# Weighted expert outputs scatter-added into one array, and expert weights split ahead, in an attention and mixture-of-experts kernel

## The diff under test

A routed row is 258 values wide: z, the gate weight and the token's number. z is written twice, once per choice, and scattered from its own copy. An expert tile's output is scaled by the row's weight and added by an indirect DMA into `sum_dram`, which already holds z; GpSimd issues these and loads the tiles. Padding rows go to 128 spare rows. The weights of one expert per attention group are split by GpSimd in eight pieces, stored to `w_split`, and loaded in split form by SyncE. beta is added in attention. The stage `combine` becomes the end of the expert stage: it loads the sums in order, normalises and stores. The diff, cut:

```diff
+ROW = D + 2
+PIECE = 512
+PIECES = 2 * WIDE // PIECE
+LOADED = 6 * 16
+RESIDUAL_STEP, BETA_STEP = 4, 5
+SPLIT_STEPS = {0: [0], 1: [1], 2: [2], 4: [3], 5: [4], 6: [5, 6], 7: [7]}
...
+class Ring:     # holds w1_hi, w1_lo, w2_hi, w2_lo, b1, b2, two experts each; attention's weights share the space
+    def load(self, eng, e):
+        r = e % RING
+        at = slice(r * WIDE, r * WIDE + WIDE)
+        eng.dma_start(self.b1[:, r * H:r * H + H], self.b1_src[e:e + 1, :].to_broadcast([P, H])).then_inc(self.came, 16)
+        eng.dma_start(self.b2[:, r * D:r * D + D], self.b2_src[e:e + 1, :].to_broadcast([P, D])).then_inc(self.came, 16)
+        eng.dma_start(self.w1_hi[:, at].bitcast(F32), self.w_split[4 * e + 0]).then_inc(self.came, 16)
...
 # attention, GpSimd
-                for b in range(GB):
-                    last = pool.tensor_scalar(z[:, b, :], x2[:, b, :], rstd[...], shift[...], ALU.mult, ALU.add)
+                for k in range(2):
+                    for b in range(GB):
+                        last = pool.tensor_scalar(z[:, b, k, 0:D], x2[:, b, :], rstd[...], shift[...], ALU.mult, ALU.add)
                 last.then_inc(z_ready, 1)
+                number(g)
...
+            def add_beta(g):
+                pool.wait_ge(z_ready, g + 1)
+                pool.tensor_tensor(x2[:, :, :], x2[:, :, :], beta_all[:, :].unsqueeze(1).to_broadcast([P, GB, D]),
+                                   ALU.add).then_inc(beta_added, 1)
+            def split(g, n):
+                half, at = n // (PIECES // 2), n % (PIECES // 2) * PIECE
+                src = stage[:, half, at:at + PIECE]
+                pool.wait_ge(stage_in[half], g * 16 + 16)
+                if not (is_first(g) and n < 2):
+                    pool.wait_ge(piece_stored[n % 2], g * (PIECES // 2 * 32) + 32 * (n // 2))
...
+                pool.tensor_scalar(piece_hi[:, n % 2, :], src, 1.0, 0.0, ALU.mult, ALU.add).then_inc(piece_step, 1)
+                pool.wait_ge(piece_step, g * PIECES + n + 1)
+                pool.tensor_tensor(piece_lo[:, n % 2, :], src, piece_hi[:, n % 2, :].bitcast(F32), ALU.subtract).then_inc(piece_ready, 1)
...
                 for b, k in picks:
                     pool.indirect_dma_start(
                         out=routed_in, out_offset=bass.IndirectOffsetOnAxis(ap=places[:, b, k:k + 1], axis=0),
-                        in_=z[:, b, :], in_offset=None).then_inc(scattered, 16)
+                        in_=z[:, b, k, :], in_offset=None).then_inc(scattered, 16)
...
 # attention, VectorE: the weights go into the rows ahead of routing_places
-                link(nc.vector.tensor_copy(weights_all[...], p_best[:, :, :]))
+                link(nc.vector.tensor_copy(z[:, :, :, D], p_best[:, :, :]))
...
 # experts, GpSimd (the splits, loads and biases there are gone)
+            def add_rows(s, j):
+                pool.wait_ge(y_ready, s + 2)
...
+                pool.indirect_dma_start(
+                    out=sum_dram, out_offset=bass.IndirectOffsetOnAxis(ap=token[:, j:j + 1], axis=0),
+                    in_=y[:, j, :], in_offset=None, compute_op=ALU.add).then_inc(added, 16)
+            def weigh_bias(s, j):
+                at = from_table(pool, tables.b2_at, s, (RING - 1) * D)
+                pool.wait_ge(h_full, 2 * s + 2)
+                pool.tensor_tensor(b2w[:, j, :], b2_all[:, bass.ds(at, D)], weight[:, j:j + 1].to_broadcast([P, D]),
+                                   ALU.mult).then_inc(b2w_ready, 1)
+            def keep_meta(s, j):
+                pool.wait_ge(rt_full, s + 1)
+                if not (isinstance(s, int) and s < 2):
+                    pool.wait_ge(added, s * 16 - 16)
...
+                pool.tensor_copy(weight[:, j:j + 1], tile[:, j, D:D + 1]).then_inc(meta_ready, 1)
+                pool.tensor_copy(token[:, j:j + 1], tile[:, j, D + 1:D + 2]).then_inc(meta_ready, 1)
+            def load(s, j):
+                row = from_table(pool, tables.x_row, s + 2 if isinstance(s, int) else pool.snap(s + 2), E * REGION)
+                pool.dma_start(tile[:, j, :], routed_in[bass.ds(row, P), :]).then_inc(tile_in[j], 16)
+            def step(s, j):
+                ...
+                    add_rows(s - 2 if fixed else pool.snap(s - 2), j)
+                ...
+                    weigh_bias(s - 1 if fixed else pool.snap(s - 1), 1 - j)
+                ...
+                keep_meta(s, j)
+                pool.wait_ge(meta_ready, 2 * s + 2)
+                if not (fixed and s + 2 >= SLOTS):
+                    load(s, j)
...
 # experts, SyncE
+            for e in range(1, E):
+                if e >= RING:
+                    done = from_table(sp, tables.end_slot, e - RING, SLOTS + 1, 1)
+                    sp.wait_ge(y_ready, done)
+                sp.wait_ge(weights.came, LOADED * e)
+                weights.load(sp, e)
...
+            for g in range(NG):
+                sp.dma_start(x2_all[:, g, :, :], rows_of(x2_dram, g)).then_inc(x2_in, 16)
+            sp.wait_ge(added, 16 * SLOTS)
+            for g in range(NG):
+                sp.dma_start(sum_all[:, g, :, :], rows_of(sum_dram, g)).then_inc(sum_in[g // 2], 16)
...
 # experts, VectorE (places_out and the split of expert 0 are gone)
-                nc.vector.tensor_tensor(y[:, j, :], yo_ps[:, 0:D], b2_all[:, bass.ds(at, D)], ALU.add).then_inc(y_ready, 1)
+                dve.wait_ge(b2w_ready, s + 1)
+                nc.vector.scalar_tensor_tensor(out=y[:, j, :], in0=yo_ps[:, 0:D], scalar=weight[:, j:j + 1], in1=b2w[:, j, :],
+                                               op0=ALU.mult, op1=ALU.add).then_inc(y_ready, 1)
...
+            for i in range(NG // 2):
+                scale(i)          # statistics, aggregate, rsqrt of a pair of groups; ScalarE then normalises
+                if i:
+                    dve.wait_ge(normed, 4 * i - 2)
+                    finish(sum_all[:, 2 * i - 2, :, :], x2_all[:, 2 * i - 2, :, :])    # gamma, residual; GpSimd takes the odd groups
...
-def combine(nc, routed_out, places_all, weights_all, cells, z_all, x2_all, gamma_all, out):
...
-                        pool.indirect_dma_start(
-                            out=y[:, j, b, k, :], out_offset=None, in_=routed_out,
-                            in_offset=bass.IndirectOffsetOnAxis(ap=rows[:, j, b, k:k + 1], axis=0)).then_inc(y_in[j][k], 16)
```

More of the change, by code:

```diff
@@ L163, in build @@
[L163 to L167, removed]
+        tables = Tables(keep)
+        ring = Ring(nc, whole, keep, w_split, b1, b2)
+        attention(nc, x, ctx_in, Wq, Wk, Wv, Wo, bo, Wg, bg, beta, x2_dram, sum_dram, routed_in,
+                  W1, W2, w_split, ident, cells, ring, tables)
@@ new lines, in build, with __init__ @@
+        experts(nc, routed_in, ident, cells, ring, tables, x2_dram, sum_dram, gamma, out)
+class Ring:
+    def __init__(self, nc, whole, keep, w_split, b1, b2):
+        self.w1_hi, self.w1_lo = keep("w1_hi", [P, RING * WIDE], F32R), keep("w1_lo", [P, RING * WIDE], F32R)
+        self.w2_hi, self.w2_lo = keep("w2_hi", [P, RING * WIDE], F32R), keep("w2_lo", [P, RING * WIDE], F32R)
+        self.b1, self.b2 = keep("b1_all", [P, RING * H], F32), keep("b2_all", [P, RING * D], F32)
+        self.came = whole.enter_context(nc.semaphore("expert_in"))
+        self.w_split, self.b1_src, self.b2_src = w_split, b1, b2
+    def load(self, eng, e):
[4 more added lines that the diff above has]
+        eng.dma_start(self.w1_hi[:, at].bitcast(F32), self.w_split[4 * e + 0]).then_inc(self.came, 16)
+        eng.dma_start(self.w1_lo[:, at].bitcast(F32), self.w_split[4 * e + 1]).then_inc(self.came, 16)
+        eng.dma_start(self.w2_hi[:, at].bitcast(F32), self.w_split[4 * e + 2]).then_inc(self.came, 16)
+        eng.dma_start(self.w2_lo[:, at].bitcast(F32), self.w_split[4 * e + 3]).then_inc(self.came, 16)
@@ L361, in next_c, with store_piece @@
                 load_c(g)
-            def turn(g, more=True):
[L364 to L367, removed]
-                if more:
-                    following = g + 2 if isinstance(g, int) else sp.snap(g + 2)
-                    next_x(following)
-                    next_c(following)
+            def store_piece(g, n):
+                sp.wait_ge(piece_ready, g * PIECES + n + 1)
+                at = n % (PIECES // 2) * PIECE
+                for lo, src in enumerate((piece_hi, piece_lo)):
+                    row = g * 4 + 2 * (n // (PIECES // 2)) + lo
+                    to = w_split[bass.ds(row if isinstance(g, int) else sp.snap(row), 1), :, at:at + PIECE]
+                    sp.dma_start(to.rearrange("a p n -> p (a n)"), src[:, n % 2, :].bitcast(F32)).then_inc(piece_stored[n % 2], 16)
@@ new lines, in load_w1, with load_w2 @@
+            def load_w1(e):
+                one = bass.ds(e, 1)
+                sp.dma_start(stage[:, 0, :].rearrange("p (k h) -> p k h", k=KD), W1[one, :, :].rearrange("a (k p) h -> p (a k) h", p=P)).then_inc(stage_in[0], 16)
+            def load_w2(e):
+                one = bass.ds(e, 1)
```

(247 more changed lines are left out.)

295 lines of the change are left out of this document (77 added, 218 removed).

## The computation

```python
# x (32, 128, 256), ctx (32, 128, 192), f32; 16 heads of 64; 8 experts, hidden 1024
def reference(x, ctx, Wq, Wk, Wv, Wo, bo, Wg, bg, W1, b1, W2, b2, gamma, beta):
    xn = layernorm(x)                                  # no gamma, no beta
    q, k, v = heads(xn @ Wq), heads(ctx @ Wk), heads(ctx @ Wv)
    x = x + merge(softmax(q @ k.T / 8) @ v) @ Wo + bo
    z = layernorm(x)
    logits = z @ Wg + bg
    top2_vals, top2_idx = top_k(logits, 2)
    scores = softmax(top2_vals)
    combine = einsum('btk,btke->bte', scores, one_hot(top2_idx, 8))
    h = gelu(einsum('btd,edh->bteh', z, W1) + b1)      # exact gelu
    y = einsum('bteh,ehd->bted', h, W2) + b2
    o = einsum('bted,bte->btd', y, combine)
    return x + layernorm(z + o) * gamma + beta
```

## Where the time went without the edit

| what | value |
|---|---|
| median of 3 runs | 1260.64 us |
| the profiled execution: its time, its span | 1260.25 us, 1258.7 us |
| mean granted TensorE clock | 0.935 |
| attention, 32 to 570 us: PE, DVE, ACT, POOL busy | 523.76, 318.79, 341.98, 221.35 us |
| last group and turn, 570 to 640 us | 40.29, 39.68, 22.68, 28.90 us |
| first expert tiles, 640 to 680 us | 21.59, 23.99, 12.26, 19.19 us |
| expert tiles, 680 to 1150 us | 461.97, 241.53, 179.31, 130.81 us |
| combine, 1180 to 1258.7 us | 0.00, 56.21, 12.12, 51.47 us |

### Profiler output for the unedited kernel

How to read it: one execution, slowest core, us unless ns; L and a number is a source line. 1 busy time by engine, 2 the same in 40 slices (tenths; PEclk the granted TensorE clock), 3 DMA queues, 4 the chain that set the end, 5 groups by cost and what they waited for, 6 DMA issues and landing times. The chain is left out here.

```text
span 1258.7 us, 26699 instructions
## 1 busy us (share of the span) xinstructions
PE 1049.5 (83%) x8003; PEld 917.2 (73%) x8004; DVE 710.7 (56%) x1717; ACT 578.6 (46%) x1350; POOL 486.1 (39%) x475
## 2 busy tenths in 40 slices
PE   0899999999999999999437999999999999992000
PEld 0688887888888888888426999999999999992000
DVE  4455656665565666556546555555555555553686
ACT  1566666666666666566122334334334343340121
POOL 3322435344544535353334040235502264404774
PEclk9999999999999999999658999999999999997555
DMA  6310212011111202020243131233322328102342
GB/s 171 122 35 2 68 34 85 26 59 50 38 62 37 79 25 75 0 68 18 83 154 115 43 123 38 62 104 127 98 67 61 106 75 300 38 30 67 113 143 91
DMA packets 69032, 97.28 MB, mean 77 GB/s; under 512 B 10816, under 2 KB 56896, under 8 KB 68992
## 3 DMA queue, kind: packets, MB, share of 16 engines
q1 hardware_dynamic: 52048, 46.54, 11.8%
q0 software_dynamic: 13888, 45.36, 11.1%
q10 hardware_dynamic: 3056, 4.86, 1.3%
HBM read 65.29 MB, written 31.46 MB: 77 GB/s over the span
## 5 line engine op out<-in xcount | busy, mean ns | idle before, releaser
L465 POOL TENSOR_TENSOR probs<-probs,row_rec 128x512 f32<-128x512 f32 x128 | 133.1, 1043 | 284.1 <-DVE row_rec L664 284.1
L726 DVE TENSOR_REDUCE neg_max<-s_ps 128x4 f32<-128x512 f32 x128 | 82.5, 686 | 169.9 <-PE s_ps L847 169.9
L1153 ACT ACTIVATE hid<-hid 128x512 f32<-128x512 f32 x142 | 89.8, 633 | 184.1 <-DVE hid L1194 184.1
L1244 PE MATMUL yo_ps<-w_hi,hT_hi 128*128 x568 | 165.4, 291 | 1.2 <-DVE hT_lo L1185 1.2
L542 ACT ACTIVATE probs<-s_ps,neg_max 128x128 f32<-128x128 f32 x512 | 147.6, 387 | 36.4 <-DVE neg_max L726 36.4
L1246 PE MATMUL yo_ps<-w_hi,hT_lo 128*128 x568 | 159.7, 281 | 0.0
L1245 PE MATMUL yo_ps<-w_lo,hT_hi 128*128 x568 | 159.6, 281 | 0.0
L1148 ACT ACTIVATE hT_hi<-ht_ps 128x512 fp32r<-128x512 f32 x142 | 77.4, 596 | 120.7 <-PE ht_ps L1277 120.7
L1194 DVE TENSOR_TENSOR hid<-h_ps,b_all 128x512 f32<-128x512 f32 x142 | 98.1, 692 | 58.8 <-PE h_ps L1246 31.1
L1244 PE MATMUL h_ps<-w_hi,rT_hi 128*128 x284 | 119.8, 422 | 3.1 <-DVE rT_lo L1180 2.8
L173 POOL TENSOR_TENSOR cells<-cells 128x1 f32<-128x1 f32 x44 | 8.8, 200 | 274.6 <-DVE y L1201 244.7
(11 more groups left out here) (198 smaller groups left out, 2579.3 us busy)
## 6 DMA issues: line engine op xcount, KB each, us to landing
w_stage<-in_L_ffn_W POOLq DMA_DIRECT2D x14, 1024.0 KB, 6.6
tile<-routed_in SPq DMA_DIRECT2D x71, 128.0 KB, 2.0
routed_out<-y SPq DMA_DIRECT2D x71, 128.0 KB, 1.7
xin<-in_x SPq DMA_DIRECT2D x8, 512.0 KB, 3.6
x_bo<-in_x SPq DMA_DIRECT2D x8, 512.0 KB, 5.0
x_dram<-x SPq DMA_DIRECT2D x8, 512.0 KB, 3.2
z_dram<-z SPq DMA_DIRECT2D x8, 512.0 KB, 2.9
b_all<-in_L_ffn_b POOLq DMA_DIRECT2D x8, 512.0 KB, 4.1
```

What stands on the lines that cost most here:

```text
L465: pool.tensor_tensor(probs[:, m % 2, a, :, :], probs[:, m % 2, a, :, :], row_rec[:, a, :].unsqueeze(2).to_broadcast([P, GB, P]), ALU.mult) ...
L726: nc.vector.tensor_reduce(neg_max[:, a, :], s_ps[:, a, :, :], AX_X, ALU.max, negate=True).then_inc(maxed, 1)
L1153: nc.scalar.activation(hid[:, 512 * a:512 * a + 512], hid[:, 512 * a:512 * a + 512], ACT.Gelu).then_inc(h_ready, 1)
L1244: mm(out, a_hi, b_hi, start=start, stop=False)
```

## Timing with the edit

The kernel now needs 2.7% more time.

The kernel became slower: 1294.53 us median (4 runs, 1293.51 to 1296.66) against 1260.56 us, a ratio of 1.0272 (95% interval 1.0254 to 1.029). The profiled execution's span is 1292.0 us against 1258.7.

What follows compares the result with a forecast made beforehand. Attention and expert tiles were taken as bound by TensorE, the tail by GpSimd's gathers. Sum: 1260.6 - 60 (tail) - 9 (turn to experts) + 15 (attention) + 15 (experts) = 1222 us, range 1190 to 1256.

Steps and rivals of the forecast that it cites:

- the end: Tail after the experts: one last scatter-add and 4 MB of loads replace 64 gathers; 55 us instead of 116, minus 60.
- the turn to the experts: Between attention and experts, 640 to 680 us: expert 0's split and the renumbering of places leave VectorE; minus 9 us.
- attention's loss: Attention: GpSimd writes z twice, z_ready comes after eight operations, not four; seven groups at 2.2 us, plus 15.
- the loss by late rounds: Expert tiles: an add in memory and 4 MB of weights per expert make some rounds exceed 6.74 us; plus 15.
- a round is about 5.0 us, and it fits: Expert tiles: GpSimd's round per tile, with today's 2.4 us scatter, is about 5.0 us against a tile's 6.74 us.
- in time: Expert tiles: the tile load, 2.0 us to landing, still arrives in time.
- The collision: Expert tiles: 4 MB of weights per expert beside the add in memory make some rounds longer than 6.74 us.
- slow case: Expert tiles: scatter-add lands after 5.1 us, round takes 7.7, 71 tiles lose 1.0 us each; about 1275 us; slower 0.11.
- The weight pieces: Attention: the weight pieces, about 1.7 us a step, fit into GpSimd's idle time.
- a pair of groups: Tail on VectorE: four pairs at about 9.5 us each: statistics 3.3, aggregation and rsqrt 3.5, gamma and residual 2.4.

## Looking back

### Why the prediction was wrong

The forecast was 1222 us, faster, with a range up to 1256; measured were 1294.5. Of its four terms, two were nearly right: the end (60 gained in the forecast, 55.8 measured) and the turn to the experts (9 and 6.8). Two were too small: attention's loss (15 and 29.3) and the loss by late rounds (15 and 66.6), and the last turned the sign.

**The main cause of the slower time: the load of the next tile waits behind a scatter-add that lands late.** GpSimd adds the output of tile s - 2, waits until the add has landed, copies weight and token of tile s, and only then issues the load of tile s + 2. When the next expert's weights are called, the add lands up to 11.4 us after its issue and not after its usual 3.9, TensorE runs out of tiles (44.9 us in seven waits), and its clock falls beside these waits (a mean of 0.83 from 836 to 866 us, between its levels of 1.2 and 2.4 GHz). With the load issued ahead of that wait, the wait itself moved one round later, and the adds still one at a time, the kernel took 1229.67 us and not 1294.53, and TensorE waited for no tile but the first.

**The step that failed: "a round is about 5.0 us, and it fits", with 15 us for the rounds that are late.** GpSimd's round, one tile from scatter-add to scatter-add, was put together from the 2.4 us that a plain scatter takes to landing. The scatter-add took 3.9 us at the median. Behind the landing come 2.8 us, 1.32 of them ahead of the tile load, which the trace calls issue (by the code, GpSimd reads the row number there); the scaled bias (1.20 us) runs within the wait. That made 6.72 us, against 6.74 us for a tile on TensorE. So the round does fit, but with no slack, and a late landing comes through to TensorE. The forecast had 15 us for such rounds; the stage from the first tile's transposes to the last matmul is 66.6 us longer than in the kernel with the load ahead (555.6 and 489.0 us). Of these, 44.9 are the waits. Nearly all the rest is the lower clock that goes with them: for the same matmuls TensorE was busy for 503.12 us and not 482.85, at a mean clock of 0.94 and not 0.99. The forecast also had the tile's own 2.0 us "in time". The load landed in 2.4 us at the median, and in 3.8 to 4.5 beside the weights; what mattered more is that it was issued late.

**The collision was named and undersized.** The forecast spoke of 4 MB of weights per expert that make some rounds longer. Weight load and scatter-add are released by the same event, the last output of an expert, so each weight load from expert 2 on meets a scatter-add: these six scatter-adds landed after 9.6 to 11.4 us. With the weights of experts 2 to 7 cut to 16 columns the kernel took 1238.07 us (one run), and of the seven waits one was left, 4.16 us, behind another 4 MB load. The forecast's slow case, an add that lands at 5.1 us in all 71 tiles (1275 us), had the right part of the kernel and the wrong shape: a few long landings and not many slightly longer ones.

The Trainium skill, page "DMA: Bandwidth & Descriptors", section "Rules for kernel authors", says that an accumulating DMA reads its destination and writes it later, and that another access in between can be lost, so one has to wait for the earlier one. No run here shows two adds in flight; the faster kernels move that wait behind the tile load and keep it.

**Attention: the reason was right, the size was too small.** GpSimd reports z after eight operations instead of four. The forecast was 15 us for it, and TensorE's wait for it rose from 8.8 to 24.1 us, by 15.3. But attention ended 29.3 us later. With z reported after the first four operations the wait fell to 8.9 us, and attention ended 20.5 us earlier (last scatter at 643.87 us and not 664.33): the 15.2 us of waiting and 5.3 us more. Beside these the trace shows the clock, a mean of 0.98 from 32 to 570 us in the changed kernel and 1.00 in this one, and up to the first tile TensorE was busy for 571.45 us and not 564.13 for the same matmuls. The forecast priced a wait by its own length and left out what the clock takes behind it. Of the 8.8 us by which attention still ends later than before the change, 6.8 are the wait for VectorE's last z (14.4 us instead of 7.6). VectorE waits there for scatters to land (6.21 us with z reported early, not at all before the change), and GpSimd issues these behind the last weight piece, which itself waits 3.68 us for a store. This part was read from the trace and not tried.

**The weight pieces: right up to 570 us.** They were forecast to fit into GpSimd's idle time. With z reported early, TensorE is busy for 523.13 of 538 us of attention with them, against 523.76 before the change. Behind that, the last piece may have a part in the wait for VectorE's last z.

**The end: nearly right, 55.8 us gained where 60 were forecast.** It takes 60.1 us after the start of the last matmul instead of 115.9, without gathers. The forecast's parts of a pair of groups (3.3, 3.5 and 2.4 us) add up to 9.2 us and not to the 9.5 it used, 1.2 us over four pairs.

**The turn to the experts: nearly right.** The forecast was minus 9. The way to the first tile got 0.9 us longer, and the tiles, once their waits are gone, take 489.0 us instead of 496.7: minus 7.7, so 6.8 in all.

With both causes taken away, the tile load ahead of the wait and z reported early, the kernel took 1204.22 us. The change's idea is worth 56 us here; its order of waits cost 90.

### What to carry to other kernels

When a DMA is moved onto another engine's queue, write down that engine's whole round, with waits, table reads and the landing of what it must wait for, and compare it with the bottleneck's round: one that only just fits turns each late landing into a loss. Issue the prefetch ahead of any wait that it does not need. And look at which event releases a bulk load: here it was the same that released the small transfer on the critical path.

### What was not expected of the hardware

A scatter-add of 128 rows kept GpSimd busy for 1.65 us, a plain scatter of 128 rows of z for 1.00, on the mean; to landing they took 3.9 and 3.3 us at the median in the changed kernel (the plain scatter 2.4 before it). Beside six loads of weights, 4.6 MB, the scatter-add took 9.6 to 11.4 us.

In the last stage of the changed kernel a VectorE operation on 128x8 values took 2.33 us and not 0.17, for just as long as GpSimd's multiply beside it (timeline):

```profile
1252.27 2.33 POOL L1246 TENSOR_TENSOR sum_all<-sum_all,gamma_all 128x1024 f32<-128x1024 f32 x1 [17.18 <-ACT sum_all L1287]
1252.29 2.33 DVE L234 TENSOR_TENSOR tmp<-tmp 128x8 f32<-128x8 f32 x1
```

By the Trainium skill, page "SBUF — State Buffer", section "SBUF: two separate sides", the two engines share a pair of ports that one instruction holds to its end, for a VectorE operation with two inputs in SBUF against a GpSimd one that reads SBUF; the trace agrees, with 2.33 us beside 2.33 us.
